# Head attention: the order in which TensorE issues the two score products of a pair

### What is the reference?

```python
q = x @ Wq.T + bq; k = x @ Wk.T + bk; v = x @ Wv.T + bv
qm = q.reshape(d_batch * NB_HEADS, q_len, d_head)     # d_head 16
km = k.reshape(d_batch * NB_HEADS, q_len, d_head)
vm = v.reshape(d_batch * NB_HEADS, q_len, d_head)
att = jnp.einsum('nqd,nkd->nqk', qm, km)
att = jax.nn.softmax(att, axis=-1)
att_out = jnp.einsum('nqk,nkd->nqd', att + batch_pos, vm)
```

### What was edited?

In each pair of steps, TensorE issued scan, score, scan, score, and then the products. It now issues scan, scan, score, score, and then the products. Operands, banks, the number of instructions and all other engines are as they were; the waits belong to the same calls and move with them.

```diff
-                    for k in range(QG):
+                    for k in range(1, QG, 2):
                         if ahead < BLOCKS:
+                            scan(ahead, (c + LEAD) % RC * QG + k - 1)
                             scan(ahead, (c + LEAD) % RC * QG + k)
+                        score(n, c, k - 1)
                         score(n, c, k)
-                        if k % 2 == 0:
-                            continue
                         if c >= LATE:
                             if c == LATE and k == 1 and n > 0:
                                 pe.wait_ge(turn_step, 2 * n - 1)
```

### What does the profiler show before the change?

How to read it: one execution, slowest core, us unless ns; L and a number is a source line. 1 busy time by engine, 2 the same in 40 slices (tenths; PEclk the granted TensorE clock), 3 DMA queues, 4 the chain that set the end, 5 groups by cost and what they waited for, 6 DMA issues and landing times. The chain is left out here.

```text
span 3318.3 us, 55607 instructions
## 1 busy us (share of the span) xinstructions
PE 2962.2 (89%) x20650; PEld 1762.7 (53%) x20650; DVE 2126.9 (64%) x3315; ACT 1781.3 (54%) x3477; POOL 792.8 (24%) x1400
## 2 busy tenths in 40 slices
PE   4687999996979999999999999999785578799999
PEld 2565788883433333333333333333253267588888
DVE  4444555443457999999999999999144344455544
ACT  3343433331214888888888888888633244334333
POOL 4544110000131222222222222211112554320000
PEclk8898999997876999999999999999987699799999
DMA  7786111104573444444444444442043488411110
GB/s 220 227 262 187 39 39 33 30 23 147 199 142 41 56 56 57 59 60 60 59 60 59 58 59 59 53 52 32 12 144 111 138 256 258 125 50 32 32 31 20
DMA packets 447084, 301.88 MB, mean 91 GB/s; under 512 B 170323, under 2 KB 421560, under 8 KB 446824
## 3 DMA queue, kind: packets, MB, share of 16 engines
q1 hardware_dynamic: 412904, 214.46, 32.4%
q0 software_dynamic: 33920, 83.93, 8.1%
HBM read 183.14 MB, written 118.78 MB: 91 GB/s over the span
## 5 line engine op out<-in xcount | busy, mean ns | idle before, releaser
L1463 DVE TENSOR_REDUCE mx_ha<-s_ps_ha 128x2 f32<-128x1024 f32 x1024 | 1242.6, 1222 | 114.4 <-PE s_ps_ha L1370 109.5
L1528 ACT ACTIVATE probs_ha<-s_ps_ha 128x512 f32<-128x512 f32 x2048 | 1108.6, 595 | 224.8 <-PE s_ps_ha L1381 91.9
L1370 PE MATMUL s_ps_ha<-ks_ha,qs_ha 48*128 48x512 f32 x2048 | 764.6, 457 | 18.7 <-DMA ks_ha<-parts_d 13.2
L1381 PE MATMUL s_ps_ha<-qs_ha,ks_ha 50*128 50x512 f32 x2048 | 754.3, 448 | 0.9 <-ACT probs_ha L1528 0.2
L1392 PE MATMUL o_ps_ha<-probs_ha,vs_ha 128*32 128x256 f32 (+1 forms) x7936 | 652.9, 401 | 21.4 <-DVE oT_ha L1490 21.4
L1370 PEld LDWEIGHTS s_ps_ha<-ks_ha,qs_ha 48*128 48x128 f32 x2048 | 315.9, 191 | 455.9 <-DVE mx_ha L1463 358.5
L885 ACT ACTIVATE probsT_a<-pT_ps_a 128x512 fp32r<-128x512 f32 x256 | 146.4, 597 | 424.4 <-PE pT_ps_a L758 424.4
L1392 PEld LDWEIGHTS o_ps_ha<-probs_ha,vs_ha 128*32 128x32 f32 x7936 | 157.1, 108 | 383.7 <-issue 185.5
L1381 PEld LDWEIGHTS s_ps_ha<-qs_ha,ks_ha 50*128 50x128 f32 x2048 | 307.8, 187 | 32.7 <-ACT probs_ha L1528 32.2
L1321 POOL TENSOR_TENSOR onorm_ha<-oT_ha,rinv_ha 128x256 f32<-128x256 f32 x32 | 19.9, 622 | 1016.6 <-DVE rinv_ha L1493 1016.6
L802 DVE TENSOR_REDUCE nmax_a<-s_ps_a 128x1 f32<-128x2048 f32 x64 | 146.7, 2292 | 168.8 <-PE s_ps_a L747 161.0
(11 more groups left out here) (198 smaller groups left out, 3936.1 us busy)
## 6 DMA issues: line engine op xcount, KB each, us to landing
xs_p<-xs_d SPq DMA_DIRECT2D x282, 128.0 KB
ys_d<-y_p SPq DMA_DIRECT2D x66, 512.0 KB
qs_ha<-parts_d SPq DMA_DIRECT2D x192, 128.0 KB, 5.8
ks_ha<-parts_d SPq DMA_DIRECT2D x192, 128.0 KB, 6.8
parts_d<-parts_hp POOLq DMA_DIRECT2D x32, 512.0 KB, 3.1
leaf_w_p<-in_wa SPq DMA_DIRECT2D x6, 1048.0 KB
leaf_w_p<-in_wb SPq DMA_DIRECT2D x6, 1040.0 KB
xs_d<-y_p SPq DMA_DIRECT2D x6, 1024.0 KB, 10.6
```

What stands on the lines that cost most here:

```text
L1370: nc.tensor.matmul(s1_ps[:, e % BANKS, :], qs[0:QKROWS, n % SLOTS, c, :], ks[0:QKROWS, n % SLOTS, g * 4:(g + 1) * 4, :].rearrange("p c t - ...
L1381: nc.tensor.matmul(out, ks[LOW:LOW + KR, n % SLOTS, c, :], qs[LOW:LOW + KR, n % SLOTS, g * 4:(g + 1) * 4, :].rearrange("p c t -> p (c t)") ...
L1463: nc.vector.reduce_max(mx[:, at:at + 2], s1_ps[:, e % BANKS:e % BANKS + 2, :], AX_X).then_inc(s1_free, 1)
L1528: nc.scalar.activation(probs[:, (n + c) % (LATE + 1), g * 512:(g + 1) * 512], s2_ps[:, turn % TURNS, :], ACT.Exp).then_inc(s2_free, 1)
```

### How fast was the old version?

| | |
|---|---|
| median of 3 executions | 3318.0 us |
| the profiled execution, its own time | 3320.07 us |
| its span | 3318.3 us |
| head attention (scan matmuls, first to last) | 955.0 to 2331 us |
| TensorE matmul busy, whole span | 2962.2 us (89%) |
| VectorE busy, whole span | 2126.9 us (64%) |
| ScalarE busy, whole span | 1781.3 us (54%) |
| VectorE busy in 2000 to 2100 us | 94.14 of 100 us |
| ScalarE busy in 2000 to 2100 us | 83.20 of 100 us |
| TensorE busy in 2000 to 2100 us | 98.07 of 100 us, granted clock 1.00 |

### Faster or slower?

New time over old: 1.0025, so close to no change.

The kernel after takes 3324.7 us against 3317.74 us, medians of 42 executions each. One of the 42 executions after, at 7268.29 us, stands apart; without it the ratio of the means is 1.0025, with a 95% interval of 1.0017 to 1.0033, so the change costs about 8 us. The profiled execution took 3326.29 us, with a span of 3324.1 us.

The account below looks back on a forecast made before the run. VectorE was taken to pace the kernel at full clock, TensorE close behind (and the pace in the early half-clock stretch). 3318 + 92 + 19 - 10 gave about 3419, lowered to 3405 us for better-hidden weight loads; 8 in 10 between 3310 and 3520.

Parts of the forecast that it names:

- The case of no more than 0.3%: Whole kernel: time within 0.3% of the kernel before, chance 0.15.
- The third slot: Each pair's four matmuls need three slots, not two: 0.24 us more, 92 us over 1024 pairs, 19 us at lower clock.
- VectorE as the pace: Where the change acts, VectorE's reductions set the full-clock period, 1.23 us per pair with its gap.
- TensorE's spare time: TensorE needs about 1.08 us per pair at full clock against VectorE's 1.23, leaving some 0.15 us.
- The second scan done 0.1 us sooner: Both scans of a pair finish about 0.1 us sooner, absorbing part of VectorE's 109.5 us idle: up to 10 us back.
- The way to the other side: Third slot fits TensorE's spare time, earlier scans shorten VectorE's gaps at block turns: about 3308 us; faster by over 0.3%: 0.1.
- The case in which nothing overlaps: No matmuls of a pair overlap: 0.30 us or more extra per pair after the slack, near or above the upper bound.

### Why was the prediction wrong?

The prediction was 3405 us, slower by 87 us. The kernel became slower by 0.25% (3324.7 against 3317.74 us), about 8 us. That lies in the low end of the range of 3310 to 3520 us, but it is a tenth of the forecast cost, and that it lies in the range is luck: no term of the sum acted. The case of no more than 0.3% had been given a chance of 0.15, slower by more 0.75.

**The cause of the measured loss.** A scan is the matmul that VectorE reads, a score the one that ScalarE reads; they use separate partitions. TensorE runs a scan and a score side by side in the new order too, but a score's signal now waits for both scans issued ahead of it. Once per (batch, head) block, right after TensorE has waited for VectorE to read the finished result, ScalarE is out of work; there it gets its first score 0.22 us later (0.80 us after the first scan instead of 0.58), the next score waits for ScalarE's bank, and the products start 0.22 us later. The semaphores' times show the signals at that place: scan, scan, score, score at 0.51, 0.74, 0.77 and 0.81 us, where the old order had the first score at 0.55. With the new order in that one pair of 32 alone, a block took 42.77 us instead of 42.55; with the old order put back in that pair alone, 42.64 instead of 42.88. The rest, 0.09 us per block, is spread over the other pairs. Its cause is not shown; it fits that in bursts with nobody to wait for, four matmuls and their products took 1.669 us grouped and 1.663 alternating. Thirty-two blocks at 0.33 us are 11 us, where 8 were measured and the traced stage grew by 10.0.

**The third slot (92 us at full clock, 19 us at half clock): wrong, and the step that failed.** I took it that the second scan must run before the scores issued behind it, so that the four matmuls of a pair of steps (two scans, two scores), which had gone two at a time, need a third slot of 0.24 us. In the trace after, scan and score still start 0.01 us apart, the products still follow 0.66 us after the first scan, and the half-clock period went from 2.16 to 2.17 us. With products behind each four, the grouped order took 1.67 us in a burst and the alternating 1.66, without the 0.24 us. In groups of eight scans and eight scores, sixteen matmuls took 2.06 us, where a start strictly in order needs about 3.4. (32 bare pairs took as long in either order, 14.5 and 14.6 us, but there the slot could have hidden behind the next pair.) In a probe with six scans issued ahead of one score, the score started ahead of the last three. (The counts of pairs were high as well: scans and scores ran together in 980 pairs, not 1024, and about 18 of them, not 40, at half clock.) The Trainium skill, "TensorE: Matmul & The Clock Gate", section "Part 3: Packing small matmuls — row/col tiling", says that matmuls both start and end strictly in program order, while weight loads for other rows are pulled ahead. By that rule the slot would have been there; the recorded starts and the times of these bursts contradict the half about starts, and the measurement decides.

**The completion order: not in the prediction.** In the probe with six scans ahead (granted clock 0.50) VectorE answered the score 1.98 us after its start, behind all six scans; with the score issued first it answered after 0.86 us. The same section of the Trainium skill says that concurrent matmuls complete in program order, and here the trace agrees. It was the price of this change, and I had not asked when each result is announced.

**VectorE as the pace, and TensorE's spare time (0.15 us per pair): wrong.** I halved the half-clock period of 2.16 us to get 1.08 us, against VectorE's 1.23. But not all of a period scales with the clock: a weight load of the scan reads 0.29 us at half clock and 0.18 at full clock, and the first scan leads the second by 0.60 us and by 0.33. A burst of the same matmuls with twice the products, and nobody to wait for, took 1.66 us at full clock; less 0.43 us for the added products that is an estimate of 1.23 us, the kernel's period. VectorE's reductions started within 0.03 us of the scan's signal in 744 of 917 cases, and 1.13 to 1.14 us apart where work was waiting for them. TensorE was the pace, so a real third slot would have cost all of its 0.24 us in every pair, an estimate of 246 us. The error had no effect only because the slot does not exist.

**The second scan done 0.1 us sooner (10 us back): wrong.** At a block's turn VectorE starts 0.77 us after the first scan, against 0.78; the second scan still starts 0.34 us after the first, and VectorE's wait for scans is 109.7 us against 109.5.

**The way to the other side (faster, 3308 us).** It assumed the third slot inside TensorE's spare time and a gain at the turns. There was no slot and no gain; at the turn ScalarE, not VectorE, is the engine that counts. The case in which nothing overlaps was put near or above the upper bound: 0.30 us in each of 1024 pairs is 307 us, about 3625 us, well above it. No run shows that case.

### What carries over to other kernels?

Where matmuls on separate partitions overlap, look at how they are recorded to start before pricing another order of issue: here pairs cost the same in either order to 0.01 us, and groups of eight 14% more. Then ask for each consumer how many matmuls are issued ahead of the one it waits for, at the point where it is idle. An engine's time at another clock wasn't to be had here by scaling a whole period; take it from a stretch at that clock, or measure the work alone.

### What did the runs show of the hardware?

- TensorE started a score ahead of three scans issued before it on other partitions, but not ahead of all six, in all eight repetitions; in groups of eight, too, the first score went ahead of three of the first eight scans, and sixteen matmuls took 2.06 us against 1.81 us alternating. How far the overtaking reaches, and what sets it, was not measured.
- A matmul's result is announced in the order of issue: two scores that started 0.34 us apart were announced 0.03 us apart, behind the scan issued ahead of them; VectorE answered 1.98 us after the start of a score behind six scans, 0.86 us with none ahead (granted clock 0.50).
- The page before puts 358.5 us of idle time at the scan's weight load down to VectorE, in gaps of 0.41 us. In the burst with products, with VectorE idle and no wait in it, the same weight load shows the same gap of 0.41 us. So that gap did not mean that VectorE was the pace.
